# Tile offsets of a group in two contiguous rows at multiples of 16 bytes

### What does this kernel compute?

```python
def gatv2(x, src, dst, wl, bl, wr, br, att, bias):
    xl = (x @ wl + bl).reshape(N, H, C)
    xr = (x @ wr + br).reshape(N, H, C)
    e = jax.nn.leaky_relu(xl[src] + xr[dst], NEG_SLOPE)
    alpha = jnp.einsum('ehc,hc->eh', e, att)
    amax = jax.ops.segment_max(alpha, dst, num_segments=N)
    ex = jnp.exp(alpha - amax[dst])
    denom = jax.ops.segment_sum(ex, dst, num_segments=N)
    a = ex / (denom[dst] + 1e-16)
    msg = xl[src] * a[:, :, None]
    out = jax.ops.segment_sum(msg, dst, num_segments=N)
    return out.reshape(N, H * C) + bias
...
h = gatv2(x, src, dst, c1_wl, c1_bl, c1_wr, c1_br, c1_att, c1_bias)
h = layer_norm(h + ffn(h, f1_w1, f1_b1, f1_w2, f1_b2), ln1_g, ln1_b)
h = gatv2(h, src, dst, c2_wl, c2_bl, c2_wr, c2_br, c2_att, c2_bias)
h = layer_norm(h + ffn(h, f2_w1, f2_b1, f2_w2, f2_b2), ln2_g, ln2_b)
x = _layernorm(x + h)
```

### What was edited?

The row of offsets for PE is stored from element 0 instead of element 1, and each ring buffer of offsets holds two rows of 20 words instead of two of 17; the buffers start at a multiple of four words. PE reads 16 words from word 0 of a buffer instead of word 1, VectorE 17 words from word 20 instead of word 17. To make room, `upto` shares the memory of `running`.

```diff
+ROOM = 20
...
+    def align(self):
+
+        self.at = -(-self.at // 4) * 4
...
-            link(nc.vector.tensor_scalar(trow[0:1, 1:STEPS + 1], tiles_b[0:1, :], float(3 * D), None, ALU.mult))
+            link(nc.vector.tensor_scalar(trow[0:1, 0:STEPS], tiles_b[0:1, :], float(3 * D), None, ALU.mult))
...
-        offs = [area.take(2 * SLOT, I32) for _ in range(RING)]
+        area.align()
+        offs = [area.take(2 * ROOM, I32) for _ in range(RING)]
...
-        upto = area.take(H * SLOT)
+        upto = running[:, 0:H * SLOT]
...
-                sp.dma_start(offs[b][0:1, :].rearrange("p (w s) -> p w s", w=2),
+                sp.dma_start(offs[b][0:1, :].rearrange("p (w s) -> p w s", w=2)[:, :, 0:SLOT],
                              tile_offsets[:, bass.ds(g * G, SLOT)].rearrange("(p w) s -> p w s", p=1)
                              ).then_inc(control[b], 16)
...
                 _, tiles = nc.values_load_multi_w_load_instructions(
-                    offs[b][0:1, 1:SLOT], engines=(PE,), min_val=0,
+                    offs[b][0:1, 0:G], engines=(PE,), min_val=0,
                     max_val=(TILES - 1) * 3 * D,
...
                     _, tiles = nc.values_load_multi_w_load_instructions(
-                        offs[c][0:1, SLOT:2 * SLOT], engines=(DVE,), min_val=0, max_val=(TILES - 1) * W,
+                        offs[c][0:1, ROOM:ROOM + SLOT], engines=(DVE,), min_val=0, max_val=(TILES - 1) * W,
```

### What did one profiled run look like?

The page is one execution under the profiler, slowest core; times in us unless marked ns, Lnnn a source line. Parts: engine busy times, 40 slices in busy tenths (PEclk is TensorE's granted clock), DMA queues, the critical chain, the costliest instruction groups (busy, mean ns, idle before and its releaser), DMA issues. The chain is left out here.

```text
span 5577.4 us, 151061 instructions
## 1 busy us (share of the span) xinstructions
PE 4073.2 (73%) x46396; PEld 3276.5 (59%) x46396; DVE 3275.9 (59%) x10737; ACT 1720.7 (31%) x3302; POOL 3503.9 (63%) x3462
## 2 busy tenths in 40 slices
PE   3677777777777777777867777777777777777777
PEld 2465566666655666665655666666666655566555
DVE  6555555555555555555755555555555555555578
ACT  1333333333333333332323333333333333333233
POOL 1676666666676676661447676666666666676421
PEclk9888888888888888888988888888888888888889
DMA  3322222222222222220012222222222222222211
GB/s 111 90 74 71 72 72 71 72 75 71 71 72 72 72 72 71 75 68 15 23 42 78 72 72 72 72 72 73 74 71 72 72 72 72 72 72 72 51 46 53
DMA packets 218192, 382.13 MB, mean 69 GB/s; under 512 B 64798, under 2 KB 133803, under 8 KB 217963
## 3 DMA queue, kind: packets, MB, share of 16 engines
q0 software_dynamic: 108912, 226.44, 16.2%
q1 hardware_dynamic: 109052, 153.49, 8.4%
HBM read 359.12 MB, written 20.57 MB: 68 GB/s over the span
## 5 line engine op out<-in xcount | busy, mean ns | idle before, releaser
L516 POOL DMA_INDIRECT work<-xl_table,work x3328 | 3294.7, 990 | 1418.8 <-issue 971.1
L550 PE MATMUL e_z<-ident,work 128*128 128x128 f32 x3328 | 1177.2, 354 | 936.5 <-issue 883.9
L552 PE MATMUL e_z<-work,xr 128*128 128x128 bf16 x9984 | 1405.1, 264 | 0.0
L552 PEld LDWEIGHTS e_z<-work,xr 128*128 x9984 | 1129.1, 123 | 158.3 <-issue 0.2
L577 PE MATMUL e_o<-work 128*128 128x132 f32 x6656 | 1079.7, 296 | 184.0 <-DVE sums L783 108.7
L550 PEld LDWEIGHTS e_z<-ident,work 128*128 128x128 f32 x3328 | 599.9, 180 | 1026.5 <-issue 944.1
L783 DVE TENSOR_TENSOR sums<-sums,e_o 128x132 f32 x3328 | 963.3, 289 | 388.2 <-PE e_o L577 95.6
L652 ACT ACTIVATE work<-e_z 128x512 f32<-128x512 f32 x832 | 497.3, 598 | 2110.7 <-PE e_z L552 2070.6
L577 PEld LDWEIGHTS e_o<-work 128*128 128x128 f32 x6656 | 844.4, 190 | 393.7 <-DVE sums L783 376.9
L727 DVE TENSOR_REDUCE work<-e_small 128x80 f32<-128x240 f32 x208 | 84.9, 408 | 1336.3 <-PE e_small L602 738.5
L564 PE MATMUL e_scores<-work,att 128*32 128x128 f32 x13312 | 564.3, 289 | 0.1
(11 more groups left out here) (122 smaller groups left out, 3500.8 us busy)
## 6 DMA issues: line engine op xcount, KB each, us to landing
work<-node_rows SPq DMA_DIRECT2D x208, 512.0 KB, 3.9
work<-xl_table,work POOLq DMA_INDIRECT x3328
work<-flag_rows SPq DMA_DIRECT2D x832, 16.0 KB
work<-in_xT SPq DMA_DIRECT2D x14, 448.0 KB, 3.8
xl_table<-work POOLq DMA_DIRECT2D x14, 448.0 KB, 3.5
xl_table<-work SPq DMA_DIRECT2D x14, 448.0 KB, 3.0
work<-in_x SPq DMA_DIRECT2D x14, 448.0 KB, 4.1
out<-work SPq DMA_DIRECT2D x14, 448.0 KB, 3.0
```

Of the source, the lines that this page charges most:

```text
L516: nc.gpsimd.indirect_dma_start(out=xg[b][:, s, 0:D], out_offset=None, in_=xl_table, in_offset=bass.IndirectOffsetOnAxis(ap=idx[b][:, s:s + ...
L550: nc.tensor.matmul(zs, xg[b][:, s, 0:D], ident[:, :], is_transpose=True, start=True, stop=False)
L552: last_i = nc.tensor.matmul(zs, m["xr3"][:, bass.ds(tiles[s] + i * D, D)], selT[b][:, s, :], start=False, stop=(i == 2))
```

### What were the times without the change?

| | before |
|---|---|
| median of three runs | 5573.6 us |
| profiled execution: time, span | 5579.1 us, 5577.4 us |
| granted TensorE clock (mean) | 0.858 |
| PE busy | 4073.2 us (73%) |
| weight load (PEld) busy | 3276.5 us (59%) |
| VectorE (DVE) busy | 3275.9 us (59%) |
| ScalarE (ACT) busy | 1720.7 us (31%) |
| GpSimd (POOL) busy | 3503.9 us (63%) |

### What was expected?

The prediction took the edge-stage group's chain through PE's register loads as the bound, its period falling to GpSimd's floor of 20.5 us a group. It counted 440 us: 5573.6 - 440 = 5133.6, say 5135 us, range 5070 to 5290 us.

### What happened to the run time?

Change in run time: -8.1%.

The changed kernel takes 5124.17 us (median of four runs, 5116.49 to 5125.37) against 5573.92 us before (median of four, 5571.23 to 5574.54): 449.75 us less, a ratio of 0.9191 with a 95% interval of 0.9175 to 0.9207. The profiled execution is 5116.49 us long with a span of 5114.8 us, and the mean granted TensorE clock rose from 0.858 to 0.903.

What follows compares the result with a forecast made beforehand.

Steps and rivals of the forecast that it cites:

- PE's gap shrinks by about 3.1 us: Edge stages, between PE's transpose and next matmul: aligning the offset row cuts the 4.29 us gap by about 3.1 us.
- 0.27 us a register: PE's register loads in the edge stages: 4.29 us of gap, or 0.27 us each if all of it is loads.
- the expectation for PE's row at a multiple of 8 bytes: Follow-up's expectation, about 0.225 us a fetch: single words 5555 to 5575 us; pairs 5160 to 5230; 16-byte lines 5120 to 5150.
- The reduction follows PE, and VectorE's loads stay hidden: Edge-stage group: small matmuls and reduction follow PE's shorter gap, VectorE's loads stay behind PE; chain gives up about 3 us.
- VectorE's loads, not PE, end last 90 times before the reduction, with 6.64 us of idle time: Before VectorE's reduction in the edge stages: its seventeen register loads, not PE, end last 90 times, with 6.64 us idle.
- a theory of two equal releasers: Follow-up's theory: VectorE's loads (9.40 us) and PE's matmuls (9.36 us) both release the reduction; PE's row alone gives 5500 to 5575 us.
- GpSimd's gathers come next and cap the gain at about 450 us: GpSimd in the edge stages: 20.5 us a group is the floor; only 447.7 us of waiting, 2.15 us a group, is removable.
- a chain about 3 us shorter: Edge-stage group's chain through PE and VectorE: gives up about 3 us of some 22.9 us, not all reaching the end.
- Slower by dearer gathers: GpSimd's gathers, packed tighter beside VectorE work, cost 1.15 us instead of 990 ns: 5660 us; chance of slower 0.02.

### Why the prediction held, and which step was misread

**The main cause.** PE's one register load of 16 offsets stood alone between two groups of 16 steps, on the chain that set the period. With the row at a multiple of 16 bytes this load fell from 3.80 to 1.10 us and PE's gap with it from 4.30 to 1.60 us a group. The group's period fell from 22.76 to 20.54 us in the first edge stage and from 23.01 to 20.63 us in the second, less than the gap, because GpSimd's gathers then set it. The two stages became 222.2 and 234.7 us shorter in the profiled executions; the medians differ by 449.75 us. Aligning PE's row alone gave 373 us (5196.95 us), aligning VectorE's alone 6 us (5563.94 us), and moving PE's row to a multiple of 8 bytes left the gap at 4.29 us and the time at 5567.3 us.

**PE's gap shrinks by about 3.1 us.** It shrank by 2.70 us. No run shows the 3.1 us: no row of the kernel before has an aligned load, and the term was the author's estimate. What the runs show is PE's load of 16 words at 3.80 us before and 1.10 us after, and VectorE's of 17 words at 3.83 and 1.34 us. The load is 3.80 us of the gap of 4.30 us; the other 0.49 us, from the load's end to PE's first matmul, is the same after the change. The prediction's 0.27 us a register, the whole gap of 4.29 us over 16, had the 0.49 us in it: by their own records the misaligned loads cost 0.24 us (PE) and 0.23 us (VectorE) a word, the aligned ones 0.07 and 0.08 us. The term was 0.4 us too large, and this did not show in the total because the gathers capped the gain first. How an aligned load comes to take less is not shown: the trace records a load as one instruction and nothing within it. The fetches that the expectation for PE's row at a multiple of 8 bytes counts are the author's estimate; of its cases only the one in which nothing but a multiple of 16 bytes helps fits the measured load of 3.80 us and time of 5567.3 us.

**The reduction follows PE, and VectorE's loads stay hidden.** The reduction came 2.89 us earlier (9.41 to 6.52 us after the transpose), 2.70 us by the gap and the rest by what PE does behind it. In the first edge stage VectorE's load ended 3.31 us ahead of the reduction before and 2.91 us ahead of it after. That part stood.

**VectorE's loads, not PE, end last 90 times before the reduction, with 6.64 us of idle time.** This step was misread. The waits put 597.8 us down to issue in 90 places, and the prediction took that label for the length of the loads. In all 87 groups looked at in the first edge stage of the kernel before, the reduction started 0.03 to 0.05 us after PE's small matmuls ended; PE released it each time. VectorE's misaligned load takes 3.83 us, not 6.64 us, and the aligned one 1.34 us. Nothing in the sum hung on it, but a theory of two equal releasers built on it was wrong: it had PE's row alone give nearly nothing, and that gave 373 of 450 us.

**What VectorE's row is worth.** The prediction gave it no time of its own, and in the kernel before it has next to none (6 us alone). Once PE's gap is short it has some: in the second edge stage one group in three starts VectorE's chain about 4.6 us after the transpose instead of 1.33 us, and there the 3.83 us of the misaligned load run past PE's small matmuls by up to 2.9 us. Of the 73 us between 5196.95 us (PE's row alone) and 5124.17 us (both) most is this: the second edge stage is 67.4 us longer, the first 6.9 us.

**GpSimd's gathers come next and cap the gain at about 450 us.** This carried the forecast, and it held. GpSimd's waiting fell from 447.7 to 17.7 us, the period settled at 20.54 to 20.63 us against GpSimd's own time of 20.5 us a group that the prediction took as the floor (20.53 us by the rows after: 3266.9 us of gathers and 1002.5 us between them over 208 groups), and PE now waits for gathered rows 108 times instead of 6. With a quarter of the gathers left out the changed kernel took 4981.73 us, 142 us less, while the kernel before, cut in the same way, took 5558.24 us, 0.2% less (one run each): the gathers bind after the change and did not before. The other half of the forecast, a chain about 3 us shorter, shows in that run too: 19.86 us a group when the gathers do not hold it, 2.90 us under 22.76 us.

**Slower by dearer gathers.** They were feared at 1.15 us each when packed tighter; they took 982 ns, 8 ns less than before. In the timeline of the kernel before, the gathers at 1506.30 and 1507.71 us, beside VectorE's work, take 1.11 and 1.35 us, and the one at 1514.39 us, with VectorE idle, 0.95 us.

### What carries over to other kernels?

A row of values that an engine loads into registers should start at a multiple of 16 bytes: here 16 words cost PE 2.70 us less each time (1.10 instead of 3.80 us), with the same number of instructions, and at a multiple of 8 bytes they still took 3.80 us. Look for such loads as idle time that the profile puts down to "issue" at the same place in each pass, and take their length from their own records, as not all of that idle time need be the load (0.49 of 4.30 us was not). Then take the next engine's own time without its waits (GpSimd's 20.5 us a group) as the cap on what can be gained. A wait put down to "issue" may also be a wait for another engine: set the start of the waiting instruction beside the end of its inputs before pricing anything by it.

### What did the runs show of the hardware?

- Starts 4 and 8 bytes past a multiple of 16 (the runs with VectorE's row alone aligned and with PE's row at a multiple of 8 bytes) cost PE the same, 3.80 us for a load of 16 words; only the multiple of 16 bytes gave 1.10 us. A price by the 16-byte lines touched (five in both misaligned cases, four when aligned) does not fit that: it would take a fifth off the load, not 71%.
- In the second edge stage one group in three (the loop's body holds three groups) shows VectorE idle for some 3 us more before its first cast (3.39 us put down to issue in the group shown), in the kernel before as well (25 of 77 groups). The trace's records place this time: it lies between the branch at the loop's end and VectorE's next instruction, 3.0 to 3.4 us in each of 32 passes through the second stage's loop in the kernel before, against 0.26 to 0.30 us in each of 32 through the first stage's; on PE the same stretch is 0.06 us in both. What takes this time, and why the two stages' loops differ, is not shown by any run here.
- The mean granted TensorE clock rose from 0.85 to 0.91 in the first edge stage (300 to 2300 us) with shorter idle times of PE. From the end of its gap to the start of the small matmuls PE took 3.93 us instead of 4.14 us (5.86 - 1.60 - 0.33 and 8.77 - 4.30 - 0.33), so the clock gave at most 0.2 us of the group's 2.2 us in that stretch.
